# A reordered pipeline of a gated delta rule: first keys projected early, first decays spread by TensorE, activation tables loaded by explicit instructions

## What was changed

The weights of the first two steps are requested at the start on SyncE's queue, behind the input and the convolution's weights; the first keys have a semaphore of their own. The keys of step one (`it` 0) are projected before the gates beta. The decays of step one are no longer read from DRAM: TensorE multiplies a broadcast row of the identity with `gb`, two products into each of two banks, and the scan reads those banks in two halves, ahead of the key norms. In the later turns the Gram product of the keys follows the third projection, the scan is moved in VectorE's order, MT comes before the scaled output, the roots come first on ScalarE and the gates change places with their neighbours. The sums over the feed-forward weights and their quantisation come one turn later. Every table of ScalarE is now loaded by an instruction of its own, placed by hand. Cut to its core:

```diff
-                                            (vz_ready, 2 * KH, VH, 2 * KD + f.it * VH * P),
-                                            (vz_ready, 4 * KH, VH, 2 * KD + VD + f.it * VH * P)):
+                for ready, tile, n, col in ((k0_in if f.it == 0 else kq_ready[p], 0, KH, KD + f.it * KH * P),
+                                            (kq_ready[p], KH, KH, f.it * KH * P),
+                                            (vz_ready[p], 2 * KH, VH, 2 * KD + f.it * VH * P),
+                                            (vz_ready[p], 4 * KH, VH, 2 * KD + VD + f.it * VH * P)):
                     sp.dma_start(w_in[p][:, :, tile:tile + n, :].rearrange("p k n c -> p k (n c)"),
-                                 w_cols[:, :, col:col + n * P]).then_inc(ready[p], 16)
-                if f.it == 0:
-                    sp.wait_ge(eg_opened, 1)
-                    sp.dma_start(eg_dram, gb[:]).then_inc(eg_out, 16)
+                                 w_cols[:, :, col:col + n * P]).then_inc(ready, 16)
+            def store_decays():
+                sp.wait_ge(eg_opened, 1)
+                sp.dma_start(eg_dram, gb[:]).then_inc(eg_out, 16)
...
+            def load_decays(f):
+                if f.it == 1:
                     sp.wait_ge(eg_out, 16)
                 if f.it >= 2:
                     sp.wait_ge(w_done, f.it - 1)
                 for h in range(2):
-                    sp.dma_start(egb[p][:, h, :], eg_steps[f.it, :, h, :].partition_broadcast(P)).then_inc(eg_ready[p], 16)
+                    sp.dma_start(egb[f.par][:, h, :], eg_steps[f.it, :, h, :].partition_broadcast(P)).then_inc(eg_ready[f.par], 16)
             def load_w_out(f):
                 if f.it >= 2:
...
+                    store_decays()
                 if a is not None and a.it >= 2:
-                    load_inputs(a)
+                    load_weights(a)
+                if a is not None and a.it >= 1:
+                    load_decays(a)
...
             sp.dma_start(x_sb[:], x.rearrange("b t d -> t b d")).then_inc(x_in, 16)
+            sp.dma_start(conv_c[:], conv_w.rearrange("(c p) j -> c (p j)", p=P)).then_inc(conv_in, 16)
+            load_weights(Step(0))
+            load_weights(Step(1))
             run(one)
...
-                if j == 0:
-                    pe.wait_ge(kq_ready[f.par], 32 * (f.turn + 1))
+                if j == 0 and f.it == 0:
+                    pe.wait_ge(k0_in, 16)
+                if j == 0 and f.it >= 1 or j == 1 and f.it == 0:
+                    pe.wait_ge(kq_ready[f.par], 32 * (f.turn + 1) - (16 if f.par == 0 else 0))
                 if j == 2:
                     pe.wait_ge(vz_ready[f.par], 32 * (f.turn + 1))
...
-                    keep_busy(5)
+                    pe.wait_ge(w_done, 1)
...
+                if f is not None and f.it == 2:
+                    sum_over_partitions()
...
-                if a is not None:
+                if a is not None and a.it > 0:
...
                 if a is not None:
-                    gram(a, 0)
+                    if a.it == 0:
+                        open_sum()
+                        spread_decays(a)
+                        gram(a, 0)
                     project(a, 2)
+                    if a.it > 0:
+                        gram(a, 0)
                 if b is not None:
                     solve(b)
                     read_out(b)
...
+            def open_sum():
+                nc.tensor.matmul(bank[SUM][:], ident[:], x_sb[:].rearrange("p b d -> p (b d)"), start=True, stop=False).then_inc(sum_open, 1)
+            def spread_decays(a):
+                pe.wait_ge(taps_ready, 1)
+                keep_busy(4, 6)
+                pe.wait_ge(eg_opened, 1)
+                for h in range(2):
+                    for i in range(KH):
+                        v = 2 * i + h
+                        last = nc.tensor.matmul(bank[5 + 2 * h][:, i * TOK:(i + 1) * TOK], ident[0:HV, v:v + 1].to_broadcast([HV, P]), gb[:],
+                                                start=True, stop=True)
+                last.then_inc(eg_spread, 1)
...
+            pe.wait_ge(wba_in, 16)
             for k in range(DC):
                 last = nc.tensor.matmul(bank[3][0:HV, 0:TOK], wba[:, k, HV:2 * HV], xT[:, k, :], start=(k == 0), stop=(k == DC - 1))
             last.then_inc(a_done, 1)
+            project(Step(0), 0)
             for b in range(NB):
                 for k in range(DC):
                     last = nc.tensor.matmul(bank[2][:, b * HV:(b + 1) * HV], xT[:, k, b * T:(b + 1) * T],
...
+                act.preload_act_table_set("sqrt_and_others")
...
+                if f is not None and f.it > 0:
+                    roots(f, c)
                 if f is not None:
                     square_queries(f)
                 if f is not None and f.it == 0:
                     tap0(a, 0)
                     silu(f, 3)
-                if f is not None or c is not None:
+                    roots(f, c)
+                    use_silu()
+                if f is None and c is not None:
                     roots(f, c)
                 if tail:
                     copy_weights(0, len(wt_all))
-                if f is not None and f.it > 0:
+                if f is not None and f.it == 1:
                     tap0(f, 3)
-                if f is not None and f.it == 1:
+                    use_silu()
                     gate(f, 0)
                 if b is not None:
                     set_u16(b)
                 if f is not None and f.it > 1:
-                    gate(f, 0)
+                    tap0(f, 3)
                 if c is not None and not tail:
                     copy_out(c)
+                if f is not None and f.it > 1:
+                    use_silu()
+                    gate(f, 0)
                 if f is not None and f.it > 0:
                     silu(f, 3)
                 if b is not None:
...
                 if a is not None:
                     silu(a, 0)
                     tap0(a, 2)
...
-                if b is not None:
-                    square_out(b)
                 if f is not None and a is not None:
                     gate(f, 1)
+                if b is not None:
+                    square_out(b)
...
-            act.dma_start(wba[:], w_ba.rearrange("(k p) n -> p k n", p=P)).then_inc(small_in, 16)
...
+            act.dma_start(hcol[:, 0:1], a_log.rearrange("(h a) -> h a", a=1)).then_inc(hcol_in, 16)
+            act.dma_start(hcol[:, 1:2], dt_bias.rearrange("(h a) -> h a", a=1)).then_inc(hcol_in, 16)
+            act.dma_start(wba[:], w_ba.rearrange("(k p) n -> p k n", p=P)).then_inc(wba_in, 16)
...
-            act.wait_ge(small_in, 48)
...
                 nc.scalar.activation(beta[:, :, :, :, b], bank[2][:, b * HV:(b + 1) * HV].rearrange("p (s i h) -> p s h i", i=KH, h=2),
                                      ACT.Exp, scale=-1.0).then_inc(beta_exp, 1)
-            act.wait_ge(a_act, 2)
-            nc.scalar.activation(gc[:], gc[:], ACT.Ln, bias=1.0).then_inc(a_act, 1)
             act.wait_ge(chain, 5)
             nc.scalar.activation(gb[:], ga[:], ACT.Exp, scale=hcol[:, 3:4]).then_inc(a_act, 1)
+            use_silu()
             act.wait_ge(taps_ready, 1)
             act.wait_ge(tap0_done, KH)
             tap0(Step(0), 1)
...
-                dve.wait_ge(eg_ready[a.par], 32 * (a.turn + 1))
+                if a.it == 0:
+                    scan_first(a)
+                    return
+                dve.wait_ge(eg_ready[a.par], 32 * (a.turn + a.par))
                 dve.wait_ge(diag_done, a.it + 1)
-                if a.it >= 1:
-                    dve.wait_ge(mt_done, a.it)
+                dve.wait_ge(mt_done, a.it)
                 dve.tensor_tensor_scan(W[:].rearrange("p h t -> p (h t)"), egb[a.par][:].rearrange("p h t -> p (h t)"),
                                        diag[:].rearrange("p h t -> p (h t)"), 0.0, ALU.mult, ALU.add).then_inc(w_done, 1)
+            def scan_first(a):
+                dve.wait_ge(eg_spread, 1)
+                dve.wait_ge(diag_done, 1)
+                for h in range(2):
+                    half = slice(h * G, (h + 1) * G)
+                    last = dve.tensor_tensor_scan(W[:, half].rearrange("p h t -> p (h t)"), bank[5 + 2 * h][:],
+                                                  diag[:, half].rearrange("p h t -> p (h t)"), 0.0, ALU.mult, ALU.add)
+                last.then_inc(w_done, 1)
             def key_norms(f):
...
+                if f is not None and f.it == 2:
+                    mean_weights()
+                if tail:
+                    norm_out(f, c)
                 if f is not None and f.it == 1:
                     scores(f, 1)
-                if tail:
-                    norm_out(f, c)
                 if b is not None:
                     set_l16(b)
-                if f is not None and f.it == 1:
-                    mean_weights()
+                if f is not None and f.it > 1:
+                    scores(f, 1)
                 if c is not None and not tail:
```

(96 more changed lines are left out.)

11 lines of the change are left out of this document (3 added, 8 removed).

## What the kernel has to compute

```python
qkvz = x @ W_qkvz; q, k, v, z = split(qkvz)          # 16 key heads, 32 value heads, 128 wide
b_gate, a = split(x @ W_ba)
q, k, v = split(silu(causal_conv(concat(q, k, v), conv_weight)))      # 4 taps
beta = sigmoid(b_gate); g = -exp(A_log) * softplus(a + dt_bias)
q, k = l2norm(q) * 128 ** -0.5, l2norm(k)
for t in range(128):                                  # per value head, S is 128x128
    S = S * exp(g[t]); S += outer(k[t], (v[t] - k[t] @ S) * beta[t]); o[t] = q[t] @ S
x = layernorm(x + (rmsnorm(o * silu(z)) * (1 + norm_weight)) @ W_out)
x = layernorm(x + masked_attention(x, ctx))
x = layernorm(x + bitlinear(silu(bitlinear(x, w1)) * bitlinear(x, w3), w2))   # ternary weights
```

## The kernel as it stood

| what | before |
|---|---|
| median of 3 runs | 334.43 us (334.09 to 336.21) |
| profiled execution | 333.75 us; its slowest core's span 332.0 us, the fastest core's 322.6 us |
| busy on the slowest core | PE 279.4 us, DVE 218.3 us, ACT 166.8 us, POOL 120.1 us |
| granted clock of the slowest core | 0.932 over the span |
| 60 to 80 us | PE busy 13.27 of 20 us, granted clock 0.67 |
| 110 to 140 us | PE busy 27.55, DVE 24.72, ACT 17.36 of 30 us, granted clock 1.00 |
| 260 to 290 us | PE busy 23.48 of 30 us, granted clock 0.78 |

### Its profile

How to read it: one execution, slowest core, us unless ns; L and a number is a source line. 1 busy time by engine, 2 the same in 40 slices (tenths; PEclk the granted TensorE clock), 3 DMA queues, 4 the chain that set the end, 5 groups by cost and what they waited for, 6 DMA issues and landing times. The chain is left out here.

```text
span 332.0 us, 8114 instructions; the slowest of 8 cores (322.6 to 332.0 us)
## 1 busy us (share of the span) xinstructions
PE 279.4 (84%) x3066; PEld 225.3 (68%) x3066; DVE 218.3 (66%) x572; ACT 166.8 (50%) x455; POOL 120.1 (36%) x301
## 2 busy tenths in 40 slices
PE   7883987378999898898989998988987994998983
PEld 6773665367868767785878688667856773886752
DVE  0569497459777969795597659677955252042683
ACT  1631668322873485359327825853493272222733
POOL 8022484182575138352705550585027300000000
PEclk9998999567999999999979999999999896589999
DMA  6256862492383138225722742383112200000000
GB/s 161 88 131 204 172 212 34 69 227 61 43 251 82 22 71 220 67 33 109 221 35 25 193 133 29 55 225 81 29 15 64 33 3 2 2 0 0 3 0 32
DMA packets 60071, 28.51 MB, mean 86 GB/s; under 512 B 40800, under 2 KB 55552, under 8 KB 60032
## 3 DMA queue, kind: packets, MB, share of 16 engines
q1 hardware_dynamic: 59440, 27.80, 35.0%
q10 hardware_dynamic: 592, 0.20, 0.3%
HBM read 25.72 MB, written 2.26 MB: 84 GB/s over the span
## 5 line engine op out<-in xcount | busy, mean ns | idle before, releaser
L970 DVE SCALAR_TENSOR_TENSOR conv<-bank,taps_w,conv 128x254 f32<-128x254 f32 (+2 forms) x192 | 77.1, 471 | 4.8 <-ACT conv L760 4.6
L465 PE MATMUL bank<-xT,w_in 128*128 128x256 f32 x256 | 65.9, 405 | 5.2 <-ACT silu_z L783 2.4
L418 POOL TENSOR_TENSOR prod<-blk,inv 64x15 f32<-64x15 f32 (+7 forms) x120 | 35.2, 293 | 67.4 <-DMA blk<-a_scratch 58.6
L465 PEld LDWEIGHTS bank<-xT,w_in 128*128 128x128 f32 x256 | 49.5, 203 | 13.1 <-DVE conv L970 2.6
L760 ACT ACTIVATE conv<-bank,taps_w 128x256 f32<-128x256 f32 x62 | 25.8, 468 | 58.7 <-PE bank L465 58.7
L420 POOL TENSOR_TENSOR inv<-inv,prod 64x15 f32<-64x15 f32 (+7 forms) x120 | 38.1, 317 | 9.4
L393 POOL TENSOR_TENSOR diag<-ident,beta 128x1024 f32<-128x1024 f32 x8 | 15.2, 1896 | 53.2 <-DVE W L980 50.9
L773 ACT ACTIVATE mixed<-conv 128x512 f32<-128x512 f32 x32 | 20.0, 625 | 26.0 <-DVE conv L970 25.9
L470 PE MATMUL bank<-w_in,xT 128*128 128x512 f32 x64 | 31.8, 620 | 0.0
L632 PE MATMUL bank<-wo,xgT 128*128 128x256 f32 x128 | 29.7, 385 | 2.3 <-ACT xgT L816 2.3
L632 PEld LDWEIGHTS bank<-wo,xgT 128*128 128x128 f32 x128 | 23.7, 190 | 6.1 <-ACT xgT L816 3.2
(11 more groups left out here) (191 smaller groups left out, 483.4 us busy)
## 6 DMA issues: line engine op xcount, KB each, us to landing
w_in<-L_attn_W_qkvz SPq DMA_DIRECT2D x16, 512.0 KB, 8.0
w_in<-L_attn_W_qkvz SPq DMA_DIRECT2D x16, 256.0 KB, 4.9
egb<-eg_scratch SPq DMA_DIRECT2D x16, 256.0 KB, 8.6
wo<-L_attn_W_out SPq DMA_DIRECT2D x8, 512.0 KB, 4.7
a_scratch<-AT SPq DMA_DIRECT2D x32, 32.0 KB, 1.7
U<-u_scratch SPq DMA_DIRECT2D x32, 32.0 KB, 2.1
w2s<-L_ffn_w SPq DMA_DIRECT2D x1, 704.0 KB, 10.6
w1s<-L_ffn_w SPq DMA_DIRECT2D x1, 640.0 KB, 8.1
```

The source lines that it names most:

```text
L418: pool.tensor_tensor(pr, col, row, ALU.mult).then_inc(inv_step, 1)
L465: last = nc.tensor.matmul(bank[j % 2][:, i * TOK:(i + 1) * TOK], w_in[f.par][:, k, tile_of(j, i), :], xT[:, k, :], start=(k == 0), stop=(k ...
L970: dve.scalar_tensor_tensor(out=z[:, seqs, s:T], in0=y[:, seqs, 0:T - s], scalar=taps_w[:, TAPS - 1 - s, ch:ch + 1], in1=z[:, seqs, s:T], o ...
```

## A guess before measuring

TensorE was taken to bound the repeated turns and chains through DMA the start. From 334.4 us, 11 us at the start and 3 us in steady turns came off and 2.5 us for table loads was added: 322.9, said as 323 us, range 317 to 330.

## Timing with the edit

Run time went up by 4.3%.

The changed kernel takes 349.12 us (348.57 to 350.42) against 334.43 us (334.09 to 336.21) for the kernel before. The ratio is 1.043, with an interval of 1.037 to 1.049. Executions in which a die ran at a lower clock than the other are left out of the ratios, here one of 346.57 us of the kernel before, with which its median is 335.32 us. The forecast was 323 us.

The account below looks back on a forecast made before the run.

Parts of the forecast that it names:

- the 11 us that it was to gain at the start: Start through step one: convolutions about 3 us, two transfer waits gone, later chain about 8 us ahead, less slow clock; together 11 us.
- 3 us from the first step's convolutions: First step's convolutions: gain only about 3 us, as VectorE has the same work to do.
- two waits on transfers: Step one: the solve's waits of 2.73 us for inverses and 2.33 us for step two's weights go.
- The low clock, 3 us back: Step one, product after the two waits: 3.69 us at clock 0.67, elsewhere 1.9 us; about 3 us of slow clock goes.
- The steady turn, 0.6 us gained over five turns: Steady turns: Gram product's 1.20 us wait goes, later ScalarE work gives back half; 0.6 us a turn, 3 us over five.
- The table loads, 2.5 us lost: End: two square-root table loads of 1.28 us, before the turned probabilities' copy and before the last roots, cost 2.5 us.
- The other side: Later U and scaled output add 1.5 us a turn, early weights 3 us, clock falls: 340 us; slower by over 1%: 0.04.
- The small first inputs: Start, in the slower case: weights loaded early hold back the small first inputs by 3 us.

## Review

### Why the prediction was wrong

**Main cause.** The change took waits out and put two others on the path that weren't in the forecast, and the 11 us that it was to gain at the start did not arrive. First, TensorE opens turn 2 (`f.it` 2) with a product over sums of the feed-forward weights, while ScalarE makes the last of these sums at the very end of the turn before: TensorE idles 5.06 us, then runs its next products at 1.2 GHz (granted clock 0.50 from 96.5 to 98.5 us, 2.05 instead of 1.05 us for the same Gram product). With these sums back in their old turns the kernel took 341.2 and 341.9 us, ratio 1.0185 instead of 1.043. Second, the scan was moved ahead of the transposes of U, while its decays were still requested behind 1.5 MB of weights. The scans waited 14.1 us in all in the profiled execution, and the transpose and the product that the solve needs waited behind them. With the decays requested first the kernel took 341.0 us, ratio 1.0183. With both mended, and two table loads, the ratio was 1.002: that is the loss against the kernel before, 4.1% or about 14 us. The result is 26 us from the forecast, and most of what these three edits don't give back is the gain at the start, told below.

**The sums.** The forecast doesn't mention that the sums and the quantisation move to a later turn; the move stood at nothing in the sum, without a reason. The step missed was to lay the new orders of two engines side by side: with the producer moved to the end of ScalarE's turn and the consumer to the head of TensorE's next, TensorE has to wait for the rest of ScalarE's turn, here 5.06 us.

**The new place of the scan.** This move of the middle turns has no term in the forecast either, and nothing in it asks when the decays arrive. In the trace of before, the scans of the middle turns came some 12 us later in the turn (9.1 us behind the 64-wide product of the solve, now 2.9 us ahead of it) and waited for nothing. First the kernel before, then the changed one, TensorE and VectorE in order of time:

```profile
103.29 1.14 PE L577 MATMUL bank<-T,AT 64*64 64x64 f32 x16
112.39 2.29 DVE L980 TENSOR_TENSOR_SCAN W<-egb,diag 128x1024 f32<-128x1024 f32 x1
```

```profile
139.77 2.38 DVE L1033 TENSOR_TENSOR_SCAN W<-egb,diag 128x1024 f32<-128x1024 f32 x1
142.67 1.14 PE L591 MATMUL bank<-T,AT 64*64 64x64 f32 x16 [0.58 <-DVE T L1120]
```

The Trainium skill, page "DMA: Bandwidth & Descriptors", section "Queues, rings and completion order", states that an engine of the DMA consumes a ring's descriptors in order, and also that transfers need not complete in that order. By the first, decays requested last start behind the weights. The trace agrees: with the two requests swapped the decays landed 5.2 us behind their request instead of 8.4 us (medians), and none of the 14.1 us of waits was left. Not all of that is the swap: in the profiles of the kernels with other edits and the old order of requests these waits came to 6.8 to 12.1 us, and with the swap and the two other edits one scan still waited 2.09 us.

**The start: 3 us from the first step's convolutions, 11 us in all by turn 2.** The forecast gave 3 us to the convolutions, and the rest to turn 1, where two waits on transfers should go. The transfers did come early: the first scan by 6.7 us and the first block product by 7.2 us. The convolutions got nothing from it. With scan, norms and scores ahead, the taps of the queries ended so late that their Gram product waited 5.05 us, and the projection of the values behind it in TensorE's order was late too, so VectorE then idled 5.54 us. I counted VectorE's work as one sum and overlooked that TensorE and ScalarE fed it in a fixed order. The first product that uses the inverses thus gained 1.8 us, not 8. With the taps of the queries first, 4.2 instead of 8.7 us lay between the first two Gram products, and yet the kernel took 346.7 to 351.7 us, since later waits swallowed it. With the taps first and sums, decays and tables mended too, the 64-wide product of turn 2 starts at 102.8 us, the median of the eight cores, and that is where the kernel before has it: of the 11 us nothing is there even then.

**The low clock, 3 us back.** The projection that had taken 3.69 us took 3.78 us. Between 60 and 80 us the granted clock fell from 0.67 to 0.51, and TensorE was busy for 11.32 instead of 13.27 us there. A forecast of clock is only as good as the forecast of idle time under it.

**The steady turn, 0.6 us gained over five turns.** The direction was right and its size too small: the wait of 1.20 us for the activated keys is gone, and with the decays requested first five turns took 147.1 us, the median of the eight cores, against 151.8 us before, so 4.7 us where 3 us were forecast. How much of this the Gram product's new place gave isn't separated. In the changed kernel itself they took 151.4 us. One turn of its slowest core took 29.3 us, where a turn had taken 30.3 us, but the next three took 31.1 to 32.6 us, with scans that waited 2.28, 3.73 and 3.41 us for decays. The stretch behind these five, up to the 64-wide product of the last solve, isn't in the forecast: it takes 25.8 instead of 23.6 us (medians), and about 26 us in every repaired kernel. No run shows why.

**The table loads, 2.5 us lost.** Here the forecast held in mechanism and size. The roots at the end start 1.30 us behind a load that had not been there, and the read-out product of the attention part waits 1.26 us for copies that the other load delays. Without the one and with the other moved back the last part takes 28.3 instead of 29.6 us and the stretch before it 22.0 instead of 23.8 us (medians of the eight cores). The kernel took 341.3 to 348.7 us, too wide to show 2.5 us by itself.

**The other side.** The forecast named a later U as the way to a slower kernel. The transposes of U were indeed late, but by waits on decays and not by the order of ScalarE that it had in mind. The small first inputs held TensorE up for 1.12 us and not for 3 us, and the clock fell where TensorE idled and not where it was dense: it was 1.00 with 28.81 of 30 us busy. A chance of 0.04 for a slower kernel was too little with two moves left unexamined.

### What to carry to other kernels

When work is moved in the order of one engine, write down for each moved piece when its last input arrives and who stands behind it, in every turn and not only in the steady one: an early place is only worth something if its inputs are early as well, and in a fixed order a late piece holds back all behind it. Move the request of a transfer together with the work that needs it, ahead of larger ones in its queue. Measure a bundle of edits piece by piece: here gains and losses lay in one change, and three small edits were worth 4%.

### What the runs showed of the hardware

A table load costs its 1.28 us also when the table asked for is the one already there: the changed kernel's last load of the square-root table follows roots with the same table, and the activation behind it starts 1.30 us later.

A very small operation of VectorE can take as long as what GpSimd does beside it. The addition of an epsilon to 128x4 values takes 0.17 us, but 1.21 us when it starts within GpSimd's product of 1.90 us, and it ends as that ends:

```profile
20.76 1.21 DVE L1056 TENSOR_SCALAR root_in<-root_in 128x4 f32<-128x4 f32 x1
...
86.24 0.17 DVE L1056 TENSOR_SCALAR root_in<-root_in 128x4 f32<-128x4 f32 x1
```

```profile
20.05 1.90 POOL L404 TENSOR_TENSOR diag<-ident,beta 128x1024 f32<-128x1024 f32 x1 [4.07 <-DVE W L1042]
```

In the kernel before the same operation never took over 0.22 us: the scan stood behind the key norms, so that GpSimd's product, which waits for the scan, came later. The Trainium skill, page "GPSIMD Engine Reference", section "Specifications", says that GpSimd's interfaces to SBUF are shared with VectorE and that it contends with VectorE's instructions in a two-port mode or with two inputs in SBUF. The rows agree in that of eight such additions only the two that started within GpSimd's product are long, this one and one at 49.15 us; which mode they ran in no row shows. No run separates this cost, which is about 1 us a case.
